# Weight chunks, the load of Wo and the swap of softmax sums at other steps in a fused attention and ternary feed-forward layer

## The diff under test

Chunks 0 to 31 are due at seven in eight steps (were five in eight), chunks 32 to 79 at five in eight from step 37 on, chunks 80 to 95 at five in eight from step 114 on (were two in five from step 142 on). Wo is loaded from step 116 (was 127); the cast of Wo to scratch is issued at chunk 40 (was 24). The swap and the add of the sums move from step 1 to step 2 of a pair, the reciprocals from steps 2 and 3 to 3 and 4. Where the second statistics step of a row tile falls just behind a copy, its quantization comes one step later.

```diff
-LATE_STEP = STEPS + 14
+LATE_STEP = 114
...
-            self.gelu[t], self.stat[t], self.rms[t] = g, (g, s1), s1 + 3
+            self.gelu[t], self.stat[t], self.rms[t] = g, (g, s1), (
+                s1 + (3 if s1 == g + 1 else 4))
...
-                if p == STEPS - 1:
+                if p == LATE_STEP + 2:
                     load_wo(0)
...
-                if g == 24:
+                if g == 40:
                     e.dma_start(out=woscr, in_=woT).then_inc(SM["dWOS"], 16)
...
                 e.drain().then_inc(SM["vEV"], 1)
+
+            def ctx_sum():
                 for r in range(4):
                     o = r ^ 1
                     e.tensor_copy(Tn[32 * r:32 * r + 32, :],
...
+            def due(g, p):
+                if g < 32:
+                    return 8 * g < 7 * (p + 1)
+                if g < NEARLY:
+                    return 8 * (g - 32) < 5 * (p + 1 - 37)
+                return 8 * (g - NEARLY) <= 5 * (p - LATE_STEP)
...
-                    if s in (2, 3):
-                        ctx_recip(s - 2)
+                    if s == 2:
+                        ctx_sum()
+                    if s in (3, 4):
+                        ctx_recip(s - 3)
...
-                    while g < NEARLY and 8 * g < 5 * (ls + 1):
+                    while g < NCH and due(g, p):
                         w_chunk(g)
                         g += 1
...
-                while g < NCH and 5 * (g - NEARLY) <= 2 * (p - LATE_STEP):
+                while g < NCH and due(g, p):
                     w_chunk(g)
                     g += 1
...
             ctx_copy(NBLK - 1)
+            ctx_sum()
             ctx_recip(0)
```

## What the kernel has to compute

```python
# x: (4, 4096, 1024) f32, 16 heads of 64
x = x + attn(layernorm(x), Wq, Wk, Wv, Wo)        # rope, softmax(q k^T / 8) v, then Wo
x = x + ffn(layernorm(x), w1, b1, w2, b2)

def weight_quant(w):                              # ternary weights
    scale = 1.0 / clip(mean(abs(w)), 1e-5)
    return clip(round(w * scale), -1, 1) / scale
def act_quant(x):                                 # rows to 8 bits
    scale = 127.0 / clip(max(abs(x), -1), 1e-5)
    return clip(round(x * scale), -128, 127) / scale
def bitlinear(x, w, b):
    return act_quant(rmsnorm(x)) @ weight_quant(w).T + b
ffn = bitlinear(gelu(bitlinear(x, w1, b1)), w2, b2)   # w1: 4096 x 1024, w2: 1024 x 4096
```

## The kernel as it stood

| | |
|---|---|
| median of 2 runs | 1857.12 us (1787.6 and 1926.63) |
| profiled execution, its own time | 1799.82 us |
| its span, core 1 (slowest) | 1798.2 us; other cores 1770.4 to 1792.3 |
| granted TensorE clock, core 1 | 0.954 of full |
| TensorE busy | 1573.1 us (87%) |
| ScalarE busy | 1348.9 us (75%) |
| VectorE busy | 1013.3 us (56%) |
| 0 to 430 us: DMA share, GB/s | 0.80, 224 |
| 430 to 520 us: VectorE and ScalarE busy of 90 us | 75.08 and 89.81 us |
| 600 to 760 us: TensorE busy of 160 us | 134.8 us |

### Profiler output for the unedited kernel

One profiled execution on the slowest core, in us unless ns is written; L12 is line 12 of the kernel. 1 busy time (PEld: TensorE's weight loads), 2 busy tenths in 40 slices (PEclk: granted clock), 3 DMA queues, 4 the chain that ended last, 5 costly groups with the idle time before them and its releaser, 6 DMA issues.

```text
span 1798.2 us, 45634 instructions; the slowest of 8 cores (1770.4 to 1798.2 us)
## 1 busy us (share of the span) xinstructions
PE 1573.1 (87%) x17530; PEld 607.9 (34%) x17530; DVE 1013.3 (56%) x1469; ACT 1348.9 (75%) x1460; POOL 222.5 (12%) x190
## 2 busy tenths in 40 slices
PE   4699997777776886999989999999899999998896
PEld 2344443222221222333323333333333333333452
DVE  5255552648888578546354745365365455456752
ACT  2345564999998768888898988788989878870652
POOL 3243451111111000100000000000100000000010
PEclk9788898999999988999999999999999999998998
DMA  9877675898878333021141111111411210130000
GB/s 210 264 221 213 207 217 166 268 223 268 259 225 256 134 110 121 35 104 61 54 156 52 52 63 52 63 63 52 156 59 56 101 48 20 61 107 13 2 23 24
DMA packets 73376, 217.54 MB, mean 121 GB/s; under 512 B 6384, under 2 KB 35184, under 8 KB 64656
## 3 DMA queue, kind: packets, MB, share of 16 engines
q1 hardware_dynamic: 41488, 109.13, 17.9%
q0 software_dynamic: 23616, 76.13, 14.7%
q10 hardware_dynamic: 8064, 29.36, 5.5%
HBM read 191.63 MB, written 31.46 MB: 124 GB/s over the span
## 4 chain that ended last, share of the span: by engine, by line
PE 63%; DVE 10%; DMA 8%; ACT 7%; DVEq 5%; issue 5%; ACTq 1%; POOL 0%; another core or an unknown queue 0%; SPq 0%; POOLq 0%
PE PS L1080 20%; PE PS L981 11%; PE PS L1005 10%; ACT Et L1237 6%; PE PS L703 6%; PE PS L1077 6%; PE PS L688 4%; PE PS L1015 4%; DMA wv_b<-wvT 2%; DMA h<-w2T 2%; DVEq L1308 2%; DVE wgt L1309 2%; DMA h<-w1T 2%; PE PS L1136 2%; DVE Tn L1271 1%
## 5 line engine op out<-in xcount | busy, mean ns | idle before, releaser
L1237 ACT ACTIVATE Et<-PS,negG 128x1024 bf16<-128x1024 f32 x1024 | 1059.0, 1140 | 148.9 <-PE PS L984 145.3
L981 PE MATMUL PS<-Qp,Kp 64*128 64x512 bf16 x1024 | 371.3, 387 | 121.7 <-ACT Et L1237 113.5
L984 PE MATMUL PS<-Qp,Kp 64*128 64x512 bf16 x1024 | 375.4, 391 | 0.0
L1005 PE MATMUL PS<-Et,Vp 128*32 128x512 bf16 x4096 | 317.5, 391 | 0.2
L981 PEld LDWEIGHTS PS<-Qp,Kp 64*128 64x128 bf16 x1024 | 89.2, 93 | 452.8 <-issue 444.0
L1080 PE MATMUL PS<-w1q,q1f 128*32 128x512 fp8e4 x3072 | 221.6, 386 | 17.2 <-DVE h L1443 12.8
L1443 DVE SCALAR_TENSOR_TENSOR h<-PS,c1o,b1b 128x512 f32<-128x512 f32 x112 | 82.9, 745 | 215.9 <-PE PS L1080 206.0
L1015 PE MATMUL PS<-Et,ones_b 128*32 128x512 bf16 x2048 | 198.2, 385 | 0.0
L1080 PE MATMUL PS<-w2q,q2f 128*32 128x512 fp8e4 x3072 | 191.0, 382 | 1.2 <-DVE q2f L1436 1.2
L703 PE MATMUL PS<-wv_b,zT 128*128 128x512 bf16 x512 | 137.8, 420 | 13.9 <-DMA wv_b<-wvT 13.9
L426 POOL TENSOR_SCALAR zb<-xs,mv,rs 128x1024 bf16<-128x1024 f32 x28 | 105.8, 3779 | 159.8 <-ACT rs L550 136.9
(11 more groups left out here) (151 smaller groups left out, 1714.2 us busy)
## 6 DMA issues: line engine op xcount, KB each, us to landing
Kp<-kscr SPq DMA_DIRECT2D x31, 1024.0 KB, 4.8
Vp<-vscr SPq DMA_DIRECT2D x31, 1024.0 KB, 6.8
h<-w2T POOLq DMA_DIRECT2D x48, 512.0 KB, 6.2
w1a<-w1T ACTq DMA_DIRECT2D x32, 512.0 KB, 6.7
h<-w1T POOLq DMA_DIRECT2D x32, 512.0 KB, 8.8
xs<-x_tm ACTq DMA_DIRECT2D x24, 512.0 KB, 6.7
kscr<-kcs SPq DMA_DIRECT2D x32, 256.0 KB, 6.3
y<-x_tm POOLq DMA_DIRECT2D x16, 512.0 KB, 8.2
```

Of the source, the lines that this page charges most:

```text
L981: e.matmul(Sp[it % 2][:, 0:512], K[0:64, j * 128:(j + 1) * 128], Q[0:64, :], start=True, stop=True, tile_position=(0, 0), skip_group_check ...
L984: e.matmul(Sp[it % 2][:, 512:1024], K[64:128, j * 128:(j + 1) * 128], Q[64:128, :], start=True, stop=True, tile_position=(64, 0), skip_gro ...
L1005: e.matmul(cV(b)[32 * r:32 * r + 32, :], Vp[b % 2][:, j, 32 * r:32 * r + 32], E[:, 512 * (r // 2):512 * (r // 2) + 512], start=(j == 0), s ...
L1237: e.activation(Et[it % NE][:], Sp[it % 2], AF.Exp, bias=negG[:, m:m + 1], scale=SCALE).then_inc(SM["aEX"], 1)
```

## Forecast, written ahead of the run

Exponentials were to pace the first query block, with VectorE nearly full, and TensorE from step 128; 8.9 + 8 + 3 = 20 us less 2 us gives net 18 us, from 1794 to 1776 us, range 1757 to 1799.

## Measured

New time over old: 1.0115, so slower.

| | before | after |
|---|---|---|
| median of all executions | 1812.25 us (26) | 1816.19 us (27) |
| lowest | 1780.2 us | 1790.72 us |
| ratio of the undisturbed executions | | 1.0115, 95% interval 1.0068 to 1.0162 |
| profiled execution, its own time, and span of its slowest core | 1799.82, 1798.2 us | 1796.92, 1795.4 us |
| first exponential to the end, median of 8 cores | 1497.9 us | 1504.5 us |

The kernel became slower, not faster, by less than the ratio says. In an execution a few cores can begin attention some 25 us late (in the trace of before cores 0 and 1 at 305.2 and 308.6 us, the others at 281.6 to 284.8). By their clocks nine of the fourteen executions that the ratio counts for the changed kernel are of this kind (1811 to 1817 us), and by their times (1780 to 1796 us) none of the nine counted for before.

A forecast was written before the change was run, and what follows sets the result against it.

The forecast's parts named there:

- the load of Wo, asked for at step 116 and not 127: Before the Wo products: asking for Wo at step 116 removes the 8.9 us for which TensorE stood still.
- the stretch behind step 140 would give 8 us for the late chunks: From step 128 on: moving 16 late chunks earlier takes back 8 of 12.2 us of TensorE waits for evacuations and turned rows.
- the swap of sums a step later would give 3 us: Behind each copy: evacuations start about 2.5 us sooner, worth about 3 us of 4.8 us of such waits.
- 16 us of extra VectorE work before step 128 would fit for a price of 2 us: Before step 128: VectorE takes 8 more chunks, 16 us, charged 2 us for short crowding around step 128.
- The 28.1 us in which VectorE had been idle: During the sum chunks: 28.1 us of VectorE idle, 27.5 behind transfers, taken as where the extra chunks can fit.
- the strongest way to a slower kernel: At step 128: VectorE enters behind by 16 us of chunks and 27.5 us of transfer stalls; TensorE stops, giving 1838 us.
- the forecast's own gains, put at 20 us: Whole kernel: Wo wait 8.9, late chunks 8 and swap of sums 3 us, together 20 us before the 2 us charge.
- a kernel slower by over 2%: Whole kernel: the outcome of a time over 2% slower than before, given chance 0.05.

## Afterwards

### Why the prediction was wrong

It said 1776 us, 1% less than before; the kernel came out about 0.4% slower by the traces and by like-for-like executions (1.15% by the ratio). The main cause: VectorE, which had been just in time for TensorE at step 64 of the first query block and was already late at its end, got more work ahead of two points at which TensorE waits for it, and TensorE stood still twice, for 19.6 us more at step 64 and for 32.0 us of the stretch from step 133 to 140. Without these two, with VectorE asked for the thresholds at step 50 and the last 16 chunks at their old pace, the same kernel is 40.0 us shorter from the first exponential on and beats the kernel before by 33.4 us (by 1.1% in the ratio of whole executions).

**That the load of Wo, asked for at step 116 and not 127, would no longer be waited for, worth 8.9 us: the wait went, but for another reason, and the term was under-sized.** 8.9 us was the wait of one core, the slowest. On the eight cores of the kernel before it was 4.1, 8.9, 7.6, 19.2, 18.4, 24.7, 25.8 and 17.9 us; core 6 for instance, 530 to 640 us:

```profile
PE PS L1080 <- DMA h<-woscr: 25.8, 1, 25.8
```

The step number did nothing: no other instruction of SyncE lies between steps 116 and 127, and in every trace the load was issued 0.14 or 0.15 us after VectorE finished chunk 79. So this wait, too, was VectorE's lateness: it finished chunk 79 at 275.3 us after the first exponential, 19 us behind the first exponential of step 127. What brought Wo forward is that chunk 79 is now due at step 112. With that and the late chunks at their old pace, steps 133 to 140 take 16.7 us instead of 37.2: the term is 20.5 us.

**That the stretch behind step 140 would give 8 us for the late chunks: right in kind, small in size.** Steps 140 to 180 take 105.6 us with the late chunks gone from them and 117.9 us with them there, all else the same: 12.3 us.

**That the swap of sums a step later would give 3 us, by shorter waits for evacuations: under-sized, and by another path.** Alone it is worth 13.8 us (1497.9 to 1484.1 from the first exponential). The waits of TensorE for evacuations did not shrink between 860 and 1600 us, they grew from 4.4 to 7.9 us (core 2). A part of the gain went by ScalarE, which waited for row statistics behind the swap and kept the exponentials back: its waits for them fell from 5.5 to 0.7 us on that core, and TensorE's waits for exponentials from 24.0 to 18.8 us. Where the rest comes from is open.

**That 16 us of extra VectorE work before step 128 would fit for a price of 2 us: this is the step that failed.** It cost 19.6 + 32.0 us.

- The count was short. By the new rates 9 chunks more are due before step 128, not 8, and 11 before the last context product; the 48 chunks before them are due by step 112, where they were due by step 126.
- The 28.1 us in which VectorE had been idle were counted as room. Nearly all of them were waits for transfers; on core 1, 17.6 us of them came at the end of the cast of Wo and behind it. With more chunks in the same time such waits did not shrink, they grew: from the first exponential to the thresholds they were 48.3 us before and 62.1 us after (medians of the cores). The cast's place did not matter: with it at chunk 24 or at chunk 40 of the changed kernel, the thresholds came 151.8 or 150.6 us after the first exponential. In the changed kernel it meets the loads of the quantizing chunks: seven chunk loads of core 1 issued between 385 and 430 us took 26.1 us to land in the median (at most 30.4), against 6.2 us over the whole execution. Cast and chunk loads are both started by GpSimd, the loads of K, Q and V by SyncE. The Trainium skill, "DMA: Bandwidth & Descriptors", Issuing engines are not separate DMA queues, says that transfers started by different engines run on the same 16 engines and interleave; the trace agrees, with 75.1% of the 16 engines' time from 390 to 430 us in GpSimd's queue (software_dynamic) and 23.7% in SyncE's (hardware_dynamic).
- There was little slack to make up for it. A chunk takes VectorE 2.21 us from start to start; five in eight steps are 1.38 us a step, the work of a pair (0.69 + 0.68 + 1.71 + 0.69 + 3.36 + 0.69 = 7.8 us in 16 steps) another 0.49, of a step of 2.01 us. The 0.14 us that are left pay back 20 us in 140 steps, and there are 77 until the late chunks begin.
- The forecast looked only at step 128. The first point at which VectorE is waited for is step 64: the total of |w2| lies in a bank that the value products of pair 4 need, and VectorE makes the thresholds from it in step 60, in program order. The new rates put 47 chunks ahead of it instead of 39: 8 x 2.21 = 17.7 us. The thresholds came 19.6 us later (131.0 to 150.6 us after the first exponential), and TensorE stood for as long. That the two numbers are so close is partly luck: VectorE's busy time up to there grew by 17.6 us (66.8 to 84.4) and its waits for transfers by 13.8, and the 12.5 us for which it had waited for TensorE were used up. With the thresholds at step 50 that stage is back at 32.4 us.
- The second point is step 133, at which the Wo products need the last context product. Eleven late chunks were due before it, through two buffers; it came 23 to 33 us behind the step's first exponential. With the late chunks at their old pace it is 1.5 to 3.1 us ahead of it.

The terms then close: -20.5 (Wo) - 12.3 (late chunks out of steps 140 to 180) - 12.9 (the swap behind step 140) + 19.6 + 32.0 = +5.9 us, where +6.6 was measured. They are read from the same stage lengths, so this is a check of one thing only: late chunks and swap, each measured by a pair of kernels, give 16.9 us for steps 140 to 180, and the changed kernel gained 16.7 there.

**That the strongest way to a slower kernel was VectorE entering step 128 behind, at 1838 us: the mechanism was the right one in kind.** VectorE was behind, the last context product came late, and TensorE stopped for it. It was put at step 128 alone, and the stall at step 64 was not seen, so that 44 us stand near 51.6 measured is luck in part. And 1838 us left out the forecast's own gains, put at 20 us and measured at 45.7; with these the kernel stayed within 2%. The forecast gave a kernel slower by over 2% one chance in twenty; the mechanism came, that outcome did not.

Left open: part of the first stall's lateness did not come back at step 133 once that stall was removed (7.1 of 19.7 us did). VectorE then waited less for transfers; what made those faster was not tried.

### What to carry to other kernels

Before work is moved ahead on an engine that runs in program order, list every point at which another engine waits for it on the way, and for each the work that now stands ahead, the waits for transfers in between, and the time by which the engine is early or late there. Before an instruction is moved, look what it waits for: the load of Wo waited for a chunk, and its step number changed nothing. Idle time that ends with a transfer was no room here for more items that need transfers. And take a stall's size from all cores: the slowest core had one of the smallest.

### What the hardware showed that was not expected

- The 512 KB chunk loads issued while the 4 MB cast from f32 to bf16 between two DRAM tensors was under way landed after 28.3 us in the median of all cores in the changed kernel and after 27.5 with the cast at chunk 24 of it, against 5.4 to 6.3 us for the other chunk loads (medians of each core). In the kernel before, with the cast at chunk 24 too and fewer chunks per step, it was 17.8 us. No run left the cast out.
- TensorE's granted clock was 0.82 in the 45 us window that begins within a stall of 24.5 us, 1.00 from 475 to 520 us, and 0.63 in the 26 us window with the second stall; in the 17 us of that stall in which TensorE did nothing it was 0.50, the lower of its two levels (1.2 and 2.4 GHz). The steps behind the first stall did not lengthen by it: steps 80 to 133 took 107.3 us, 107.4 before.
- In one execution two or four cores can begin attention 20 to 30 us later than the others. In the traces these were neighbours (0 and 1, 6 and 7, or 4 to 7), with a mean clock of 0.950 to 0.961 over the execution, where the others had 0.963 to 0.980; what sets this off was not looked into.
